# One rope product per q and k, sums in the rotation of three work banks, first maxima in two halves, early unread matmuls, and a new hand-written order

## The chip, the core and the metric

The kernel runs on one core of a Trainium2 chip. The core has five engines that run at the same time, each through its own list in order: TensorE (matmuls, PE; its weight loads are listed as PEld), VectorE (DVE), ScalarE (ACT), GpSimd (POOL) and SyncE (SP, which here only issues DMA transfers). They wait for each other on semaphores. The metric is the device time of one execution in microseconds, the median of several.

## What is computed

The input x is 4 sequences ("items") of 512 tokens with 128 features, in fp32. Three layers follow:

```python
x = x + 0.5 * ffn(layernorm(x))      # items 0..3 of the kernel
x = x + cosine_attention(layernorm(x))
x = x + 0.5 * ffn(layernorm(x))      # items 4..7 of the kernel
# ffn(x): x += mla(rmsnorm(x)); x += moe(rmsnorm(x))
# mla: q = x Wq; latent = layernorm(x Wdkv) * g + b; k = latent Wuk; v = latent Wuv
#      16 heads of 8; rope on q and k; causal softmax(q k / sqrt(8)) v; Wo
# rope: (x1, x2) -> (x1 cos - x2 sin, x1 sin + x2 cos), x1 and x2 the halves of a head
# moe: 4 experts 128 -> 512 -> 128, relu; the best expert by gate alone counts
```

## The kernel before, in words

Eight passes of the ffn are made, items 0 to 7 (items 4 to 7 are the four sequences after the middle attention). Every item is cut into small **events**, which belong to streams: "f" is the front (layer norm, transposes, latent, q, k, rope, and for items 4 to 7 the middle attention ahead of it), "m" the row maxima of the scores (20 units an item on L932 to L945), "s" the scores that are exponentiated (24 units), "p" the weighted sums of v (four groups of four heads), "c" the chain from the attention's output to the expert masks, and "e" the 16 pairs of HIDDEN and second, the expert matmuls. One string, MERGE (L117), says in which order the events of all streams follow each other. Each engine walks through this one order and does its own part of each event, so an engine waits in order and what stands behind a waiting instruction waits too.

**Banks.** PSUM, where matmuls write, has eight banks. Two pairs are the score tiles SC (taken in turns by the score and max units). Two are the work banks W, taken in turns by all events of kind "work" (`by_turns`, L142); one, A[0] ("accum"), belongs to the weighted sums, one, A[1] ("accum_y"), to the experts' output. A work event waits on TensorE until the bank's last user has read it out (L787).

**Rope.** q and k each have two weight matrices: the plain one and a turned one, whose halves are swapped, one of them negated. Two products Q and QR (K and KR) are made, DVE multiplies the first by cos into rope_a (L905), the second by sin into rope_b (L907), and adds them (L910). The result is split in three bf16 parts by DVE and ACT (split_q, split_k), and SP stores the parts to DRAM and loads them back, stacked, as qs and ks (`store_stack`, `load_stack`).

**Maxima.** The scores are first made by query on TensorE (`max_unit`), DVE takes each row's maximum (`maxima`, L929), splits its negative in three bf16 parts (`split_max`, event "nmax"), TensorE turns them (event T_NMAX), ACT copies them, and SP takes them by way of DRAM into three more rows of qs (`load_nmax`). Then the score units can run: matmul, exponential on ACT into pT (L505), the causal cut on POOL. An item's first score unit waits for these rows.

**Set-up.** Event "0" makes the k and v weights. Event "1" makes what the experts need of their biases and the split expert weights: DVE has 128x2048 operations and TensorE 64 matmuls (L589, L591), of one column and of 128 columns. In the order before, "1" stands behind the maxima of item 0, ahead of its first score unit.

Of the kernel before, what the change touches and what calls it, by code (L numbers as in the profile page):

```python
# [79 lines left out]
MAX_TILES = {"02": ((0, 0, 0), (2, 0, 128)), "3": ((3, 0, 0),), "1": ((1, 0, 0), (1, 1, 256))}  # L80
N_SCORE, N_MAX = 3 * NPAIR, len(MAX_UNITS)
# [9 lines left out]
FRONT = ("moments", "norm", "T_N", "LATENT", "zn", "Q", "QR", "split_q", "T_Z", "K", "KR", "split_k")  # L91
# [3 lines left out]
def events_of(stream, item):  # L95
# [22 lines left out]
ff0ffffffffffffffmmffmsmmfmmmmmfmffmmmmmmmmmmfmf1sssssssmmpsmsspmmspsmsmsmmpspmssmpssmmssmsmsmmpsmpm  # L118
mmpppmpfccssffssfcsssffsscfsscffpccpssffsspscfpseeseecsseesfspceemspemmeeemmppmmeecsspemmpmmeeemmemp
epmmeeemmeemcemmeecfmeesfeccfssffseesscsfsseffpccsspfscsfspffsecppssffeesseepssfffmmeesefmmpmeppsmff  # L120
fsmfesmfecmmppmefeffmecepmmfeemmcfmmeeceemmmeeeseefmeecfceecfeccfssffsseecsssfffsppefsecssfefffeseee
ssefeessceesspemmppsmffemmffsecsseemmefsffmsffffmmppmmppppmepmfmcfmmemfmeemmfeeeemeceeeesffssccfesse
efcssfscscfsscfpfepssffssppffeesseecssfeefssceeemmeepmemepsffmmppmmeememeemfpmmeessffffmsfffffmmppmc
eemepemmmcfffeeemceeeffsfsseceessfffscsefcfsspsccfscsfspfessppfecesseeeffsscffespmfmepmmpmsffssffepm
meeffsmfspmmppmempsmmeememeffceemmeemmmcfffmeecefeeefssffsessfssfsspcffespsffscfesspppcssceesspsscce
mmeppsmesemmecseesmemecemmpppmmeeepmmeeemmeeceemmcscmmeemeeeemmeeeecceeeccssecceesseesseecsseeesspps
seepssceesseessppsseepssppssepeecppepececeeeeeecceecceeecceeeeeeeceeeeeeeeceeeeeeeeceeeeeeeeeeeeee
# [3 lines left out]
def schedule():  # L131
    rest = {name: iter([e for item in range(N_ITEM) for e in events_of(name, item)]) for name in STREAMS}
    setup = {"0": ("setup", 0, 0), "1": ("setup", 1, 0)}
# [8 lines left out]
def by_turns(kinds):  # L142

    taken = [event for event in SCHEDULE if event[0] in kinds]
    return {event: (i % 2, i // 2 + 1) for i, event in enumerate(taken)}


WORK_AT = by_turns(("work",))
SCORE_AT = by_turns(("score", "max"))


def program(nc, x_in, out, w):
    ctx = ExitStack()
    with ctx:
        def sb(name, shape, dt=F32):
# [1013 lines left out]
```

## Time and profile before

| | |
|---|---|
| median of 3 runs | 690.87 us (690.38 to 694.11) |
| the profiled execution's own time | 686.81 us |
| its span, first to last instruction | 684.8 us |
| TensorE busy | 592.8 us (87%) |
| VectorE busy | 481.9 us (70%) |
| ScalarE busy | 328.9 us (48%) |
| GpSimd busy | 167.8 us (25%) |

The profile is of one execution. Its own time is 2.0 us longer than its span, and 4.06 us shorter than the median of the runs. Times in it count from the span's start. "Idle before" of a row is the idle time of the row's engine just before it, with the instruction that ended the idle time. The granted clock is a share of TensorE's full 2.4 GHz; 0.50 is its lower level, 1.2 GHz.

### The profile page before, as it was taken

Reading aid. Unit: us, or ns where it says so; the run is one execution under the profiler, and the core shown is the slowest. Engines: PE = TensorE matmul, PEld = TensorE weight load, DVE = VectorE, ACT = ScalarE, POOL = GpSimd, SP = SyncE. Lnnn points to the kernel's source line nnn. Section 1 sums busy time; section 2 is a strip of 40 time slices with the busy share of each in tenths; the row PEclk is TensorE's granted clock in tenths of the full one; section 3 lists DMA queues with packets and bytes.
Section 4 is the critical chain, followed back from the end, with each engine's and each line's share of the span. In section 5 each row is a group of like instructions: output and inputs, shape, how many; then the busy total and the mean of one; then the engine's idle time right before and its main releaser. Section 6 shows DMA issues by size and latency. Waiting matters only on the chain.

```text
span 684.8 us, 11184 instructions
## 1 busy us (share of the span) xinstructions
PE 592.8 (87%) x3778; PEld 302.8 (44%) x3778; DVE 481.9 (70%) x1879; ACT 328.9 (48%) x474; POOL 167.8 (25%) x328
## 2 busy tenths in 40 slices
PE   3354577678998989989899989999999989999997
PEld 1121342144445444644445444554446435644553
DVE  3579835677698779976798769987898679531321
ACT  1101133438634864267533863458534862497442
POOL 4010022235302430133302430054204420233200
PEclk9865566599999999999999999999999999999999
DMA  6451140002500350005300170005400340000000
GB/s 214 123 137 47 53 122 1 1 7 63 154 1 6 101 147 1 1 7 154 92 2 7 37 198 13 1 6 155 94 0 7 111 121 1 7 17 1 1 15 15
DMA packets 29744, 38.45 MB, mean 56 GB/s; under 512 B 3412, under 2 KB 25048, under 8 KB 29400
## 3 DMA queue, kind: packets, MB, share of 16 engines
q1 hardware_dynamic: 29688, 37.74, 19.8%
q8 instruction: 30, 0.49, 0.3%
q14 instruction: 26, 0.21, 0.1%
HBM read 22.66 MB, written 15.60 MB: 56 GB/s over the span
## 4 chain that ended last, share of the span: by engine, by line
PE 43%; DVE 6%; issue 2%; ACT 2%; DVEq 0%; ACTq 0%
PE accum_y L780 12%; PE accum L766 5%; PE work L611 3%; PE score L743 3%; PE work L598 3%; PE score L754 3%; PE work L613 3%; PE work L603 3%; PE work L612 3%; DVE junk L929 2%; PE work L620 2%; PE work L658 1%; ACT pT L505 1%; PE accum_y L778 1%; PE work L641 1%
## 5 line engine op out<-in xcount | busy, mean ns | idle before, releaser
L929 DVE CUSTOM_DVE_ANT_0 junk<-score,mask_q 128x384 bf16<-128x384 f32 (+3 forms) x512 | 216.8, 486 | 42.2 <-PE score L743 41.3
L505 ACT ACTIVATE pT<-score 128x1024 f32<-128x1024 f32 (+1 forms) x192 | 160.9, 881 | 62.2 <-PE score L754 61.1
L456 POOL TENSOR_SCALAR_AFFINE_SELECT pT<-pT 128x256 f32<-128x256 f32 x256 | 103.5, 425 | 260.5 <-ACT pT L505 259.8
L573 ACT ACTIVATE hid<-work,b 128x512 f32<-128x512 f32 x128 | 88.0, 689 | 129.9 <-PE work L613 128.5
L780 PE MATMUL accum_y<-hid,w 128*128 128x512 f32 x256 | 136.5, 616 | 0.1
L743 PE MATMUL score<-ks,qs 64*128 64x384 bf16 (+3 forms) x512 | 61.5, 327 | 28.6 <-DVE row_max L929 14.6
L611 PE MATMUL work<-xe,w 128*128 128x512 f32 x128 | 80.9, 632 | 0.3 <-DVE res L1016 0.2
L766 PE MATMUL accum<-pT,v 128*32 128x512 f32 (+3 forms) x1024 | 80.7, 459 | 0.0
L754 PE MATMUL score<-qs,ks 64*128 64x512 bf16 (+3 forms) x512 | 60.2, 308 | 13.6 <-ACT pT L505 8.3
L446 POOL TENSOR_TENSOR powout<-powin,half_pow 128x4 f32<-128x4 f32 (+1 forms) x24 | 29.5, 1228 | 137.5 <-DVE powin L875 92.4
L743 PEld LDWEIGHTS score<-ks,qs 64*128 64x128 bf16 x512 | 18.7, 96 | 81.5 <-issue 36.1
L780 PEld LDWEIGHTS accum_y<-hid,w 128*128 128x128 f32 x256 | 42.9, 190 | 20.2 <-issue 11.0
L613 PE MATMUL work<-xe,w 128*128 128x512 f32 x128 | 50.8, 396 | 0.0
L612 PE MATMUL work<-xe_low,w 128*128 128x512 f32 x128 | 50.6, 395 | 0.0
L754 PEld LDWEIGHTS score<-qs,ks 64*128 64x128 bf16 x512 | 18.8, 94 | 71.3 <-ACT pT L505 29.7
L766 PEld LDWEIGHTS accum<-pT,v 128*32 128x32 f32 x1024 | 29.9, 114 | 42.5 <-issue 39.6
L929 DVE DVE_READ_ACCUMULATOR2_ANT row_max<- 128x1 f32 x512 | 42.5, 83 | 0.0
L1007 DVE TENSOR_TENSOR xe<-n2T_high,work 128x512 fp32r<-128x512 f32 x32 | 21.9, 685 | 24.6 <-PE work L641 24.2
L527 ACT ACTIVATE oT_raw<-accum 128x512 f32<-128x512 f32 x32 | 19.0, 594 | 39.7 <-PE accum L766 39.7
L611 PEld LDWEIGHTS work<-xe,w 128*128 128x128 f32 x128 | 24.2, 189 | 28.7 <-issue 22.5
L612 PEld LDWEIGHTS work<-xe_low,w 128*128 128x128 f32 x128 | 24.4, 191 | 14.2 <-issue 13.8
L446 POOL TENSOR_TENSOR powout_b<-powin_b,half_pow 128x4 f32<-128x4 f32 x8 | 8.3, 1033 | 77.8 <-DVE powin_b L967 77.8
(145 smaller groups left out, 727.3 us busy)
## 6 DMA issues: line engine op xcount, KB each, us to landing
qs<-q_stack_d SPq DMA_DIRECT2D x32, 256.0 KB, 4.4
ks<-k_stack_d SPq DMA_DIRECT2D x32, 256.0 KB, 5.2
q_stack_d<-parts SPq DMA_DIRECT2D x8, 384.0 KB, 2.6
k_stack_d<-parts SPq DMA_DIRECT2D x8, 384.0 KB, 2.8
q_stack_d<-parts SPq DMA_DIRECT2D x8, 256.0 KB, 2.9
k_stack_d<-parts SPq DMA_DIRECT2D x8, 256.0 KB, 3.1
x_item<-in_x SPq DMA_DIRECT2D x4, 256.0 KB, 7.4
w<-in_W2T SPq DMA_DIRECT2D x1, 1024.0 KB
```

The source lines that it names most:

```text
L446: pool.tensor_tensor(dst[:, 0:cols], src[:, 0:cols], half_pow[:, 0:cols], ALU.pow).then_inc(given.sem, 1)
L456: ins = pool.affine_select(out=tile, in_=tile, compare_op=ALU.is_ge, fill=0.0, base=0, pattern=[[0, 2], [1, P]], channel_multiplier=-1)
L505: nc.scalar.activation(pT[:, g % 2, half:half + 2, first:last], SC[i][:, :, 0:last - first], ACT.Exp, scale=SCALE).then_inc(sc_free[i].sem, 1)
L573: nc.scalar.activation(hid[:, c % 4, :], W[i][:, :], ACT.Relu, bias=b1[:, c:c + 1])\
L611: pe.matmul(bank[:, :], high, x_high, start=True, stop=False)
L612: pe.matmul(bank[:, :], high, x_low, start=False, stop=False)
L613: return pe.matmul(bank[:, :], low, x_high, start=False, stop=True)
L743: last = pe.matmul(SC[i][:, j, to:to + cols], qs[item % 2][head(j), p, qt * P:cols], ks[item % 2][head(j), p, 0:cols], start=True, stop=True)
L754: last = pe.matmul(SC[i][:, j, at:at + T - q0], ks[item % 2][head(j), p, q0:q0 + P], qs[item % 2][head(j), p, q0:T], start=True, stop=True)
L766: last = pe.matmul(A[0][32 * j:32 * j + 32, q0:T], v[:, kt, 4 * g + j, :], pT[:, g % 2, j, at:at + T - q0], start=(i == 0), stop=(i == NT ...
L780: pe.matmul(A[1][:, :], w2[:, c, :], hid[:, c % 4, :], start=(c == 0), stop=(c == NCH - 1))\
L929: ins = V_.tensor_tensor_reduce(junk[:, i, spare:spare + cols], SC[i][:, j, to:to + cols], mask_q[:, T - cols:T], 1.0, -3e38, ALU.add, ALU ...
```

## The change

- The turned weights go, and with them the products QR and KR. The rope on DVE now multiplies the one product by cos over all 128 partitions, and by sin in two instructions of 64 partitions each, which write to the other half's partitions; the sine table's upper half is negated once, in the set-up.
- The bank "accum" becomes a third work bank. A weighted sum is now a work event (SUM0 to SUM3) and takes its bank by turns with all the others; the same holds for the two set-up events.
- For item 0 the maxima are cut in two: after 10 of the 20 units come a split (nmax), a turning (T_NMAX10) and a trip by way of DRAM for the first four pairs of heads, after the other 10 a second one. Score units 0 to 11 of item 0 wait for the first, units 12 to 23 for the second.
- 100 matmuls of 128x512 bf16, which nobody reads, go into accum_y (event "w"). By their places in the new order 58 stand ahead of the first max unit (9 ahead of the event LATENT_W, 20 ahead of T_Z, 8 ahead of K, 15 ahead of split_k, 6 ahead of OWN), 37 between it and score unit 0 of item 1, five after that.
- The order is a new one. Event "1" (now OWN) stands ahead of the first max unit; item 1's front stands behind item 0's first maxima; all 20 max units of item 1 stand behind the last score unit of item 0, where before they were mixed with its score units; T_N2 and LOGIT of item 0 and T_N and LATENT of item 2 stand ahead of score unit 0 of item 1, where before they stood behind it. The last events (HIDDEN and second of item 7, turn_y, T_Y) are the same.

The core of the diff (lines that only follow from these, and the rest of the order, are left out):

```diff
+N_WARM = 100
...
-FRONT = ("moments", "norm", "T_N", "LATENT", "zn", "Q", "QR", "split_q", "T_Z", "K", "KR", "split_k")
+FRONT = ("moments", "norm", "T_N", "LATENT", "zn", "Q", "split_q", "T_Z", "K", "split_k")
...
-        names = (*(("max", m) for m in range(N_MAX)), "nmax", "T_NMAX")
+        cuts = (0, N_MAX // 2, N_MAX) if item == 0 else (0, N_MAX)
+        names = [x for a, z in zip(cuts, cuts[1:]) for x in (*(("max", m) for m in range(a, z)), ("nmax", z), f"T_NMAX{z}")]
...
-        names = [x for g in range(NG) for x in (("sum", g), ("out", g), f"T_OUT{g}")]
+        names = [x for g in range(NG) for x in (f"SUM{g}", f"T_OUT{g}")]
...
-ff0ffffffffffffffmmffmsmmfmmmmmfmffmmmmmmmmmmfmf1sssssssmmpsmsspmmspsmsmsmmpspmssmpssmmssmsmsmmpsmpm
+wwwwwwwwwff0fffffwwwwwwwwwwwwwwwwwwwwfwwwwwwwwfswwwwwwwwwwwwwwwfwwwwww1mmmmmmmmmmmfmmmmmmfssmfmsfsmw
+mssmmsffswwmssffpssfsswwwswpfwswspfswwsspswsspsmpmmpmmsmwwwwwmmmwpwmwwwwwwwwmmmcmmmmmmmmcfwwwmwwfwww
...
-def by_turns(kinds):
+def by_turns(kinds, banks):
 
     taken = [event for event in SCHEDULE if event[0] in kinds]
-    return {event: (i % 2, i // 2 + 1) for i, event in enumerate(taken)}
+    return {event: (i % banks, i // banks + 1) for i, event in enumerate(taken)}
-WORK_AT = by_turns(("work",))
-SCORE_AT = by_turns(("score", "max"))
+WORK_AT = by_turns(("work",), 3)
+SCORE_AT = by_turns(("score", "max"), 2)
...
-        W = [ctx.enter_context(nc.psum_tensor(f"work{i}", [P, 512], F32)) for i in range(2)]
-        A = [ctx.enter_context(nc.psum_tensor(name, [P, 512], F32)) for name in ("accum", "accum_y")]
+        W = [ctx.enter_context(nc.psum_tensor(f"work{i}", [P, 512], F32)) for i in range(3)]
+        accum_y = ctx.enter_context(nc.psum_tensor("accum_y", [P, 512], F32))
...
-            def load_nmax(item):
-                sp.wait_ge(*read_out(item, "T_NMAX"))
-                sp.wait_ge(*nmax_loaded.at(item, 0))
+            def load_nmax(item, last):
+                pairs = pairs_of(item, last)
+                use = item + (last == N_MAX)
+                sp.wait_ge(*read_out(item, f"T_NMAX{last}"))
+                sp.wait_ge(*nmax_loaded.at(use, 0))
                 sp.dma_start(nmax_d, nmaxT[:, :]).then_inc(nmax_stored.sem, 16)
...
-                    act.wait_ge(*sum_full.at(item, k + 1))
-                    if k >= 2 or item:
-                        act.wait_ge(*filled(*((item, f"T_OUT{k - 2}") if k >= 2 else (item - 1, f"T_OUT{k + 2}"))))
-                    nc.scalar.activation(oT_raw[:, k % 2, :], A[0][:, :], ACT.Copy).then_inc(sum_free.sem, 1)
+                elif k.startswith("SUM"):
+                    g = int(k[3:])
+                    if g >= 2 or item:
+                        act.wait_ge(*(filled(item, f"T_OUT{g - 2}") if g >= 2 else filled(item - 1, f"T_OUT{g + 2}")))
+                    copy(item, k, oT_raw[:, g % 2, :], whole)
...
+            def weighted_sum(g):
+                def emit(bank):
+                    for i, (kt, (at, q0)) in enumerate(KT_AT.items()):
+                        for j in range(4):
+                            last = pe.matmul(bank[32 * j:32 * j + 32, q0:T], v[:, kt, 4 * g + j, :],
+                                             pT[:, g % 2, j, at:at + T - q0], start=(i == 0), stop=(i == NT - 1))
...
+            def warm(n):
+                if n == 0:
+                    pe.wait_ge(setup_pool, 2)
+                pe.matmul(accum_y[:, :], ident_b[:, :], mask_q[:, :], start=True, stop=True)
...
-                    if k == 0:
-                        pe.wait_ge(*nmax_loaded.at(item, nmax_loaded.per))
+                    if k == 0 or k == N_SCORE // 2 and item == 0:
+                        pe.wait_ge(*nmax_loaded.at(item + (k > 0 or item > 0), nmax_loaded.per))
                     score_unit(item, k)
...
+                V_.tensor_scalar(sin[P // 2:, :], sin[P // 2:, :], -1.0, None, ALU.mult)
...
-                for m in (wq, wk):
-                    V_.tensor_scalar(m[:, 1, 0:P // 2], m[:, 0, P // 2:P], -1.0, None, ALU.mult)
-                    last = V_.tensor_copy(m[:, 1, P // 2:P], m[:, 0, 0:P // 2])
...
-                if name in "QK":
-                    V_.tensor_tensor(rope_a[:, :], W[i][:, :], cos[:, :], ALU.mult).then_inc(w_free[i].sem, 1)
-                    return
-                V_.tensor_tensor(rope_b[:, :], W[i][:, :], sin[:, :], ALU.mult).then_inc(w_free[i].sem, 1)
+                V_.tensor_tensor(rope_a[:, :], W[i][:, :], cos[:, :], ALU.mult)
+                for half in range(2):
+                    h0, h1 = 64 * half, 64 - 64 * half
+                    ins = V_.tensor_tensor(rope_b[h1:h1 + 64, :], W[i][h0:h0 + 64, :], sin[h0:h0 + 64, :], ALU.mult)
+                ins.then_inc(w_free[i].sem, 1)
                 dve.wait_ge(*read_out(item, name))
                 V_.tensor_tensor(rope_a[:, :], rope_a[:, :], rope_b[:, :], ALU.add).then_inc(qk_ready[s].sem, 1)
```

## Rows read from the trace of the kernel before

**Rows 1.** The page, busy time of each engine (share of span, instructions).

```profile
PE 592.8 (87%) x3778; PEld 302.8 (44%) x3778; DVE 481.9 (70%) x1879; ACT 328.9 (48%) x474; POOL 167.8 (25%) x328
```

**Rows 2.** The windows view: length, then busy us of each engine, clock.

```profile
51.00:76.00 25.00, 13.18 (x54) 3.48 (x54) 23.41 (x104) 1.74 (x3) 0.00 (x0) 0.53 0.10 32
76.00:94.00 18.00, 13.37 (x66) 10.88 (x67) 10.60 (x16) 1.85 (x3) 0.00 (x0) 0.51 0.54 146
94.00:144.00 50.00, 35.01 (x273) 11.33 (x272) 29.75 (x139) 22.70 (x28) 12.59 (x32) 0.73 0.04 8
...
150.50:684.80 534.30, 504.98 (x3292) 263.35 (x3292) 386.10 (x1477) 294.48 (x427) 142.78 (x267) 1.00 0.18 49
```

**Rows 3.** Groups by line and shape on TensorE, from 150.5 us on.

```profile
L603 PE MATMUL work<-znT,wk 128*128 128x512 f32 x24 | 12.5, 623 | 1.6 <-ACT znT L491 1.4
...
L598 PE MATMUL work<-ident,n 128*128 128x128 f32 x56 | 9.0, 283 | 4.3 <-DVE n L974 2.9 <-DVE zn L864 0.8 <-DVE n L864 0.6
```

**Rows 4.** Timeline of item 0: K products, rope, split, stack, first maxima.

```profile
25.16 3.65 PE L603 MATMUL work<-znT,wk 128*128 128x512 f32 x4 [3.44 <-ACT znT L491]
...
29.71 0.69 DVE L910 TENSOR_TENSOR rope_a<-rope_a,rope_b 128x512 f32<-128x512 f32 x1
...
32.55 0.69 DVE L918 TENSOR_TENSOR parts<-rope_b,parts 128x512 bf16<-128x512 f32 x1 [0.69 <-ACT parts L515]
...
42.03 1.03 PE L743 MATMUL score<-ks,qs 64*128 64x128 bf16 x6 [0.57 <-issue]
```

**Rows 5.** Timeline of TensorE: K and KR later in the span.

```profile
164.20 1.96 PE L603 MATMUL work<-znT,wk 128*128 128x512 f32 x4
```

**Rows 6.** Groups by line and shape on VectorE, whole span.

```profile
L864 DVE TENSOR_SCALAR u<-x_item,mv,powout 128x128 f32<-128x128 f32 x32 | 12.0, 448 | 0.0
...
L907 DVE TENSOR_TENSOR rope_b<-work,sin 128x512 f32<-128x512 f32 x16 | 11.0, 690 | 7.9 <-PE work L603 7.7
...
L955 DVE TENSOR_TENSOR o<-work,recip 128x128 f32<-128x128 f32 x32 | 9.3, 292 | 1.1
...
L817 DVE TENSOR_SCALAR lat_affine<-ident,lng 64x64 f32<-64x64 f32 x1 | 0.2, 240 | 0.0
L819 DVE TENSOR_SCALAR wdkv<-wdkv,n1w 128x64 f32<-128x64 f32 x1 | 0.2, 235 | 0.0
```

**Rows 7.** Timeline of the experts' set-up and the first score units.

```profile
80.59 0.17 DVE L833 TENSOR_SCALAR relu_b<-b 128x16 f32<-128x16 f32 x1
...
81.24 6.99 PE L589 MATMUL accum_y<-relu_b,w 128*128 128x1 f32 x32 [4.13 <-DVE relu_b_by_e L836]
...
94.34 0.61 PE L754 MATMUL score<-qs,ks 64*128 64x512 bf16 x6
...
94.77 5.87 ACT L505 ACTIVATE pT<-score 128x1024 f32<-128x1024 f32 x7 [14.82 <-PE score L754]
```

**Rows 8.** Timeline of VectorE: two pairs' maxima, two last units, the split.

```profile
67.36 0.29 DVE L929 CUSTOM_DVE_ANT_0 junk<-score,mask_q 128x128 bf16<-128x128 f32 x1
...
72.56 0.42 DVE L929 CUSTOM_DVE_ANT_0 junk<-score,mask_q 128x256 bf16<-128x256 f32 x1
...
75.50 0.19 DVE L938 TENSOR_SCALAR nmax_parts<-row_max 128x64 bf16<-128x64 f32 x1
```

**Rows 9.** Timeline of TensorE: sums, last turned maxima, first score of item 1.

```profile
141.06 2.36 PE L766 MATMUL accum<-pT,v 128*32 128x512 f32 x32
143.96 0.40 PE L627 MATMUL work<-ident_b,nmax_parts 128*128 128x128 bf16 x4 [0.54 <-DVE nmax_parts L942]
...
150.53 0.39 PE L754 MATMUL score<-qs,ks 64*128 64x512 bf16 x2 [1.29 <-DMA qs<-nmax_d]
```

**Rows 10.** Timeline of TensorE: neighbouring 512-column passes at full clock.

```profile
171.16 0.40 PE L612 MATMUL work<-xe_low,w 128*128 128x512 f32 x1
171.40 0.40 PE L613 MATMUL work<-xe,w 128*128 128x512 f32 x1
```

**Rows 11.** Groups on ScalarE: the copy of a weighted sum.

```profile
L527 ACT ACTIVATE oT_raw<-accum 128x512 f32<-128x512 f32 x32 | 19.0, 594 | 39.7 <-PE accum L766 39.7
```

More of the change, by code:

```diff
@@ L132, in schedule @@
     rest = {name: iter([e for item in range(N_ITEM) for e in events_of(name, item)]) for name in STREAMS}
-    setup = {"0": ("setup", 0, 0), "1": ("setup", 1, 0)}
+    rest["w"] = iter([("warm", n, 0) for n in range(N_WARM)])
+    setup = {"0": ("work", "LATENT_W", 0), "1": ("work", "OWN", 0)}
     out = [setup[x] if x in setup else next(rest[x]) for x in "".join(MERGE.split())]
@@ L319, in read_out, with pairs_of @@
             return w_free[i].at(0, k)
+        def pairs_of(item, last):
+            return slice(0 if last < N_MAX or item else NHALF, NHALF if last < N_MAX else NPAIR)
         def bank_of(item, name):
@@ L408, in _ @@
                     load_stack(item, 1, 1)
-                elif k == "T_NMAX":
-                    load_nmax(item)
+                elif what == "work" and k.startswith("T_NMAX"):
+                    load_nmax(item, int(k[6:]))
                 elif k == "T_Y":
@@ L500, in exponential @@
                 if unit % 6 == 0 and (item or g > 1):
-                    act.wait_ge(*sum_full.at(item, g - 1))
+                    act.wait_ge(*(filled(item, f"SUM{g - 2}") if g > 1 else filled(item - 1, f"SUM{g + 2}")))
                 i, k = scores(item, "score", unit)
@@ L548, in _ @@
                     if item:
-                        act.wait_ge(*sum_full.at(item, 0))
+                        act.wait_ge(*filled(item - 1, f"SUM{NG - 1}"))
                     else:
@@ L701, in stage @@
                     g = int(name[5:])
-                    pe.wait_ge(*sum_free.at(item, g + 1))
+                    pe.wait_ge(*read_out(item, f"SUM{g}"))
                     return transposes(lambda t: oT_raw[:, g % 2, t * P:(t + 1) * P])
@@ L756, in score_unit @@
                 last.then_inc(sc_full[i].sem, 1)
-            def weighted_sum(item, g):
-                pe.wait_ge(*causal.at(item, 6 * g + 6))
-                pe.wait_ge(*sum_free.at(item, g))
-                if item == g == 0:
-                    pe.wait_ge(setup_dve, 4)
-                for i, (kt, (at, q0)) in enumerate(KT_AT.items()):
-                    for j in range(4):
-                        last = pe.matmul(A[0][32 * j:32 * j + 32, q0:T], v[:, kt, 4 * g + j, :],
-                                         pT[:, g % 2, j, at:at + T - q0], start=(i == 0), stop=(i == NT - 1))
-                last.then_inc(sum_full.sem, 1)
             def second(item, c):
@@ L1069, in run @@
             def run(what, k, item):
-                if what == "setup":
-                    (setup_latent, setup_experts)[k]()
+                if k == "LATENT_W":
+                    setup_latent()
+                elif k == "OWN":
+                    setup_experts()
                 elif what == "mid_moments":
```

147 lines of the change are left out of this document (77 added, 70 removed).

## The prediction, made before the changed kernel was run

> **What bounds the kernel now.** I read the page first. TensorE is busy 87% of the span and VectorE 70% [rows 1], so TensorE is the bound on average. The windows view shows that the average mixes two parts. From 150.5 us on, where score unit 0 of item 1 starts [rows 9], TensorE is busy 504.98 of 534.3 us at full clock and idle for 29.3; VectorE has 386.1 of work there, 72% [rows 2]. In that part a microsecond of TensorE work taken away is a microsecond won, and VectorE has room. Before 150.5 us TensorE waits. Item 0 has to go through front, stack, maxima, turned maxima and scores one after the other. In 51 to 76 us VectorE takes maxima 94% of the time, TensorE is half idle and its clock is at 0.53 on average, near the lower level. In 94 to 144 us, where score units of item 0 and max units of item 1 alternate, no engine is full and the mean clock is 0.73 [rows 2]. So I ask two questions: how much earlier does the long part begin, and how much less TensorE work is in it?
>
> **How much earlier: item 0 up to its first maxima.** The last K step before: products K and KR take 3.65 us at the lower clock [rows 4]; two such products at full clock take 1.96, so one is 0.98 [rows 5]. After the change one product comes at 25.16, and VectorE needs cos, two sine multiplies and the add. A multiply takes 0.69 [rows 6]. No row shows a 64-partition multiply of 512 columns; below, half of 0.69; above, 0.69. A 64x64 operation took 0.240 us and a 128x64 one 0.235 [rows 6]: columns set the time, so I take 0.69 each. With 0.1 of waits that is 25.16 + 0.98 + 4 x 0.69 + 0.1 = 29.0, against 29.71 + 0.69 = 30.4 before [rows 4]: 1.4 us won. If the 9 matmuls issued from the end of the set-up's memsets on bring the full clock, the latent and Q products in front are shorter too; between 0 and 1.8 us, I take 1.0, with the new sine scaling (at most a multiply's 0.69) in it. So the split ends near 33.24 - 2.4 = 30.8. From there to the first max unit the trip by way of DRAM took 42.03 - 33.24 = 8.8 [rows 4]; SP's list has the same transfers in this place. That gives 39.6.
>
> OWN now lies in this trip. VectorE's first part takes 0.65 (80.59 to 81.24), then TensorE's 64 matmuls took 13.1 at the lower clock (81.24 to 94.34) [rows 7]; at full clock they would be half, 6.6. From 30.8 that ends at 38.1 or 44.6, and the first max unit stands behind it on TensorE. The first is hidden by the trip, the second costs 5.0. The 21 unread matmuls just ahead may start it at full clock, but before the clock stood at 0.51 from 76 to 94 us although TensorE ran these matmuls back to back for most of it [rows 2, 7], so I take 41.0 for the first max unit. VectorE's long operations of OWN run beside the same wait. The 13.1 us no longer stand ahead of the first score unit.
>
> The 58 unread matmuls ahead: a 512-column pass at full clock starts 0.24 us after its neighbour (171.16, 171.40) [rows 10], the nearest row to a bf16 one. All 58 are 14 us, at half clock 28, and they lie in waits: 9 before the weights are there, 20 while ScalarE is at two casts that stand ahead of the copy that K needs, 21 behind the last product of item 0's front. At half clock throughout, up to 4 us would lie on the chain; I take none and keep 4 for the range.
>
> **From the first maxima to item 1's first score.** Two pairs of heads take 72.56 - 67.36 = 5.2 us on VectorE, the two last units of a half 75.50 - 72.56 = 2.9, the split, four operations of which the first has 0.19, 0.8 [rows 8]. A half is 2 x 5.2 + 2.9 = 13.3, so the first split ends at 41.0 + 13.3 + 0.8 = 55.1. From turning the maxima to the score matmul that they release it took 150.53 - 143.96 = 6.6 [rows 9]: score unit 0 starts near 61.7, 32.6 earlier than the 94.34 before [rows 7]. VectorE has the second half's 13.3, the split, and item 1's norm: eight operations of at most 0.448 [rows 6], 3.6, and its statistics, an estimate of nearly as much, together 6.6. So the second split ends near 75.8 and, a trip of 6.6 and some tenths in ScalarE's list later, units 12 to 23 may start at 83. Twelve units on ScalarE go by at 5.87 / 7 = 0.84 [rows 7], 10.1; two sums stand between (2.36 each at full clock [rows 9]), of which ScalarE's two-bank lead hides part; I add 3.4. So item 1's maxima start at 96.5. They now run alone: two halves, 26.6, three divisions of two operations of 0.292 [rows 6] and the split make 29.2, then the trip of 6.6 [rows 8, 9]: score unit 0 of item 1 at about 132.3. Before it was 150.5. **18.2 us won**, with bounds of 12 (OWN and the sums at the lower clock) and 24 (first max unit at 39.6, divisions and second trip hidden).
>
> The cover for the 37 unread matmuls here is item 1's maxima: VectorE sets their end. Without cover they would cost 37 x 0.24 = 8.9.
>
> **How much less work after it.** Items 2 to 7 lose QR and KR. K and KR of these items take 12.5 us [rows 3], Q and QR, of the same size, as much, and half of both goes: 12.5. Ahead of the mark move T_N and T_N2 (56 matmuls in 14 such events take 9.0 [rows 3], 0.64 each) and LATENT and LOGIT, with twice as many matmuls each and fewer columns (at most 1.28, I take 1.0): 3.3. Behind it stand five unread matmuls, 1.2. The 504.98 becomes 490.4. **14.6 us won** if the 29.3 us of idle stay; that is the value I take. The rope's 12 further multiplies bring VectorE 8.3, to 394 of 519, 76%: hidden; if VectorE had no room, 8.3 would show. The last events are the same, so the end stays as it is.
>
> A third work bank against one bank for sums: ScalarE waited 39.7 us in all for sums to be filled [rows 11]; that is the reader waiting, and no row shows TensorE waiting for a work bank. The gain is between 0 and half of the idle time, 15 us; I take 0. The loss is the first rival below.
>
> The sum: 684.8 - 18.2 - 14.6 = 652.0 of span. The profiled execution's own time was 686.81, 2.0 above its span, which gives 654.0; the median of the runs is 4.06 above that execution, so I forecast **658 us** for the median.
>
> **The rivals.** *A bank held by a sum* (slower). The rotation is fixed, so TensorE's third work event after a SUM waits until ScalarE has copied it (0.594 [rows 11]), and ScalarE works in order: with two exponentials of 0.84 in front the bank is free 2.3 us after the sum. Where two small work events follow, TensorE and everything behind it stand. At 1.0 us lost for each of 32 sums the gain of 33 is gone; at the full 1.3 for each: 658 + 41.6 = 700. Against it: the order puts score units, HIDDEN and second between most of them. Chance 0.05.
>
> *The clock wavers in the long part*, as it did at 0.73 in 94 to 144 us [rows 2], since banks go round in threes: 490 / 0.73 = 671 in place of 490, 839 us. Against it stands a clock of 1.00 over 534.3 us with two banks going round [rows 2]. The Trainium skill, "TensorE: Matmul & The Clock Gate", section "A second HAM failure mode: psum-queue depth-cycling", says that cycling through PSUM banks can leave small idle times that make the clock swing between its levels; by that rule this part would be slower, and the trace of the kernel before disagrees. Chance 0.02.
>
> *Only the products count.* The early order gives nothing, since OWN, the sums and the trips run at the lower clock and TensorE waits in other places: 690.87 - 14.6 = 676, between 668 and 684. Chance 0.16.
>
> *Idle falls too.* With three banks the 29.3 halves: 658 - 15 = 643. Chance 0.14.
>
> *No change*: VectorE's added work and new waits take back what the products give, within 0.5% (3.5 us, about what a measurement of this kernel can tell) of 690.87. Chance 0.04.
>
> The forecast, 650 to 667, has 0.59. From the cases: faster 0.89, same 0.04, slower 0.07. The range takes in the third and fourth rival: 641 to 676.
>
> **What would show it.** Right: first max unit near 40 to 42 us, score unit 0 of item 0 near 62, of item 1 near 132; QR and KR gone and TensorE busy near 490 from there on; 64x512 multiplies of 0.69. Wrong: OWN's matmuls at the lower clock beyond 42 us; TensorE idle after SUM events with a ScalarE releaser; VectorE as the releaser of many TensorE waits; TensorE running unread matmuls while a transpose or a score unit is ready.

## The result, and the profile after

The changed kernel took 682.51 us, the median of 6 runs (680.06 to 692.48), against 691.94 of the kernel before beside it: a ratio of 0.9861 with a 95% interval of 0.9824 to 0.9899. Two repeats gave 0.9936 (0.9906 to 0.9965) and 0.9875 (0.9819 to 0.9931). So it is faster by 0.6 to 1.4%, where 4.8% was forecast: 658 us, with a range of 641 to 676. The first profiled execution of the changed kernel was a disturbed one, so the rows below are those of the first repeat, `again`: span 683.1 us, its own time 684.82. That is 2.4 us below the median of `again`, as the profile before was 4.06 below its own, so a microsecond or two between the two traces says nothing.

The page of `again`, busy time of each engine, which answers to [rows 1]:

```profile
PE 599.0 (88%) x3843; PEld 307.2 (45%) x3850; DVE 493.7 (72%) x1896; ACT 326.5 (48%) x475; POOL 166.6 (24%) x328
```

The windows view of `again` (as [rows 2]; score unit 0 of item 1 now starts at 139.73):

```profile
139.70:683.10 543.40, 501.70 (x3249) 261.51 (x3250) 389.27 (x1468) 291.49 (x425) 138.25 (x264) 0.97 0.18 49
...
140.00:150.00 10.00, 8.54 (x38) 2.34 (x34) 6.87 (x18) 7.31 (x10) 4.26 (x10) 0.57 0.00 0
...
243.00:251.00 8.00, 7.75 (x64) 3.87 (x61) 5.90 (x26) 2.91 (x4) 0.41 (x1) 0.79 0.36 84
...
400.00:408.00 8.00, 7.98 (x68) 4.08 (x69) 5.79 (x26) 2.14 (x3) 0.77 (x2) 0.79 0.40 91
...
449.00:460.00 11.00, 10.94 (x44) 6.82 (x45) 4.79 (x23) 5.97 (x8) 4.00 (x9) 0.54 0.00 0
```

Groups by line and shape of `again` in the long part, from 139.73 us on (as [rows 3]; QR and KR are gone, the K products are 12 matmuls where they were 24):

```profile
L604 PE MATMUL work<-ident,n 128*128 128x128 f32 x48 | 8.0, 292 | 2.8 <-DVE n L994 2.8
...
L609 PE MATMUL work<-znT,wk 128*128 128x512 f32 x12 | 6.6, 631 | 0.9 <-ACT znT L501 0.9
```

The timeline of `again`: K and the rope, OWN's matmuls, first max unit, score unit 0 of item 0, first max unit of item 1, its turned maxima, the wait ahead of T_N2, LATENT and LOGIT, and its first score unit (these answer to [rows 4, 7, 9]), then three late waits:

```profile
24.05 1.02 PE L609 MATMUL work<-znT,wk 128*128 128x512 f32 x2
...
25.88 1.39 DVE L924 TENSOR_TENSOR rope_b<-work,sin 64x512 f32<-64x512 f32 x2
...
31.39 3.73 PE L595 MATMUL work<-relu_b,w 128*128 128x1 f32 x32 [0.90 <-DVE relu_b_by_e L852]
35.05 5.32 PE L597 MATMUL work<-w,relu_b_by_e 128*4 128x128 f32 x32
40.31 0.61 PE L769 MATMUL score<-ks,qs 64*128 64x128 bf16 x6
...
61.82 0.61 PE L780 MATMUL score<-qs,ks 64*128 64x512 bf16 x2 [0.70 <-DVE row_max L946]
...
99.15 0.39 PE L769 MATMUL score<-ks,qs 64*128 64x128 bf16 x4 [1.97 <-issue]
...
130.71 0.61 PE L633 MATMUL work<-ident_b,nmax_parts 128*128 128x128 bf16 x4
...
136.75 0.66 PE L604 MATMUL work<-ident,n 128*128 128x128 f32 x4 [1.70 <-DVE n L994]
137.24 1.00 PE L626 MATMUL work<-wdkv,nT 128*128 128x64 f32 x8
138.09 1.71 PE L626 MATMUL work<-gate,n2T 128*128 128x4 f32 x8
139.73 1.04 PE L780 MATMUL score<-qs,ks 64*128 64x512 bf16 x6
...
242.72 0.39 PE L769 MATMUL score<-ks,qs 64*128 64x128 bf16 x4 [3.80 <-DMA ks<-k_stack_d]
...
399.96 0.61 PE L769 MATMUL score<-ks,qs 64*128 64x128 bf16 x6 [3.25 <-issue]
...
449.06 1.12 PE L604 MATMUL work<-ident,n 128*128 128x128 f32 x4 [2.03 <-DVE n L994]
449.97 1.81 PE L626 MATMUL work<-wdkv,nT 128*128 128x64 f32 x8
```

Waits of TensorE by releaser in the long part (total us, times, longest), first in the kernel before, from 150.53 us on:

```profile
PE score L743 <- issue: 10.5, 6, 3.2
PE score L754 <- ACT pT L505: 3.6, 6, 1.0
PE work L598 <- DVE n L974: 2.9, 2, 1.8
...
PE work L598 <- DVE xe_low L1008: 0.5, 1, 0.5
PE work L627 <- DVE n L1061: 0.4, 1, 0.4
```

and then in `again`, from 139.73 us on:

```profile
PE score L769 <- issue: 9.1, 4, 3.2
PE score L769 <- DMA ks<-k_stack_d: 4.8, 2, 3.8
PE score L780 <- ACT pT L515: 4.1, 13, 0.6
PE work L633 <- DVE nmax_parts L962: 4.0, 4, 1.2
PE score L769 <- DVE row_max L946: 3.5, 9, 0.7
PE work L604 <- DVE n L994: 2.8, 3, 2.0
```

What to see. The start of the first score unit of item 0 is where it was forecast, at 61.82. The start of item 1's is at 139.73 and not at 132.3. Then the long part, which was to become 14.6 us shorter, becomes 9.1 us longer (543.4 after, 534.3 before). For the table I add up, over windows of 2 us, busy time times one minus the granted clock; what is left of the busy time is the work at full clock.

| long part, us | length | idle | lost to the clock | work at full clock |
|---|---|---|---|---|
| before, from 150.5 | 534.3 | 29.3 | 1.7 | 503.3 |
| `again`, from 139.7 | 543.4 | 41.7 | 12.3 | 489.4 |

So 13.9 us of TensorE's work did go, as foreseen. Idle time took back 12.4 and the clock 10.6. Of the idle, 3.4 us is at the first max units of an item, where TensorE waits for the stack (9.1 + 4.8 against 10.5; where the profile says "issue" it names no releaser, and in the code these units wait for both stacks). Another 3.6 is at the turned maxima (4.0 against 0.4), and 3.5 at max units waiting for VectorE, of which before has no row of 0.2 us or more. Waits at score units for ScalarE are 4.1 us here and were 3.6. Of the 12.3 us lost to the clock 4.2 are lost at the very start, where the granted clock is 0.57 over 140 to 150 us, behind the wait of 1.70 us for VectorE at 136.75. The rest is behind the three late waits: 0.79 over 8 us after the wait of 3.80 us at 242.72, 0.79 at 400 to 408 us after the one of 3.25, and 0.54 at 449 to 460 us, where TensorE is busy 10.94 of 11 us, after one of 2.03.

### The profile page after: what moved, and what is told of

Read it like the earlier page. It is cut to its first block, busy times and chain, and to the rows that moved or that the text cites. A ratio compares the mean times of both kernels' runs of the same rounds, so it can differ in the third digit from the quotient of the medians.

```text
span 690.7 us, 11324 instructions
## 1 busy us (share of the span) xinstructions
PE 606.5 (88%) x3850; PEld 310.2 (45%) x3850; DVE 493.6 (71%) x1896; ACT 326.7 (47%) x475; POOL 167.2 (24%) x328
## 4 chain that ended last, share of the span: by engine, by line
PE 46%; DVE 38%; ACT 7%; issue 5%; POOL 2%; DMA 2%; SPq 0%; DVEq 0%; ACTq 0%; POOLq 0%
DVE junk L946 21%; PE accum_y L794 10%; PE work L674 6%; ACT pT L515 4%; PE score L780 4%; PE work L617 3%; PE work L604 3%; PE work L626 3%; PE work L609 3%; PE score L769 3%; PE work L619 3%; PE work L618 3%; PE accum_y L801 2%; DVE rope_b L924 1%; DMA ks<-k_stack_d 1%
## 5 line engine op out<-in xcount | busy, mean ns | idle before, releaser
L515 ACT ACTIVATE pT<-score 128x1024 f32<-128x1024 f32 (+1 forms) x192 | 160.7, 885 | 34.3 <-PE score L780 33.6
L617 PE MATMUL work<-xe,w 128*128 128x512 f32 x128 | 83.3, 651 | 1.0 <-DVE res L1036 0.5
L674 PE MATMUL work<-pT,v 128*32 128x512 f32 (+3 forms) x1024 | 79.9, 455 | 0.7 <-POOL pT L466 0.5
L780 PE MATMUL score<-qs,ks 64*128 64x512 bf16 (+3 forms) x512 | 63.5, 320 | 10.1 <-ACT pT L515 5.2
L619 PE MATMUL work<-xe,w 128*128 128x512 f32 x128 | 51.2, 400 | 0.0
L780 PEld LDWEIGHTS score<-qs,ks 64*128 64x128 bf16 x512 | 19.2, 96 | 69.5 <-issue 31.2
L674 PEld LDWEIGHTS work<-pT,v 128*32 128x32 f32 x1024 | 30.1, 113 | 42.0 <-issue 38.9
L501 ACT ACTIVATE oT_raw<-work 128x512 f32<-128x512 f32 x32 | 19.1, 598 | 57.6 <-PE work L674 57.6
L801 PE MATMUL accum_y<-mask_q,ident_b 128*128 128x512 bf16 x100 | 30.0, 436 | 5.9 <-POOL mask_q L450 5.9
```

The source lines that it names most:

```text
L515: nc.scalar.activation(pT[:, g % 2, half:half + 2, first:last], SC[i][:, :, 0:last - first], ACT.Exp, scale=SCALE).then_inc(sc_free[i].sem, 1)
L617: pe.matmul(bank[:, :], high, x_high, start=True, stop=False)
L619: return pe.matmul(bank[:, :], low, x_high, start=False, stop=True)
L674: last = pe.matmul(bank[32 * j:32 * j + 32, q0:T], v[:, kt, 4 * g + j, :], pT[:, g % 2, j, at:at + T - q0], start=(i == 0), stop=(i == NT ...
L780: last = pe.matmul(SC[i][:, j, at:at + T - q0], ks[item % 2][head(j), p, q0:q0 + P], qs[item % 2][head(j), p, q0:T], start=True, stop=True)
L801: pe.matmul(accum_y[:, :], ident_b[:, :], mask_q[:, :], start=True, stop=True)
```

## The experiments

The theories that the expectations speak of: A, the waits for the stack and the clock behind them take the gain; B, the rotation of three banks holds TensorE; C, the unread matmuls hold it up; D, the new order gives the early gain back later; E, VectorE's added multiply is in chains that TensorE waits for; F, ScalarE's earlier copy of a sum delays its exponentials; G, the removed products are worth their TensorE time; H, TensorE's work does not set the length of the long part.

### The new kernel with one thing undone

`again` is the changed kernel as it is.

> The changed kernel once more, nothing altered. It is the base of the runs beside it. In its first profile the long part (from score unit 0 of item 1 on) had six stretches with the clock at 0.50 that together lost 18.5 us, four of them right behind a wait of 2.4 to 3.7 us ahead of the first max unit of an item. Theory A (this wait, and the clock that falls behind it, took the gain back): time 678 to 684, and in an undisturbed profile the waits at the first max units are there again, 1 to 4 us each, with fewer stretches at the lower clock. Theory B (the rotation of three banks holds TensorE): waits on work banks of 20 us in all.

It gave 687.18 us, ratio 0.9936, above the 678 to 684 expected. The changed kernel's place against the experiments is therefore known to about half a per cent only; I compare with 0.9861 to 0.9936. The runs up to `rope_1mul` were made on the chip of `again`, those from `mix` on on the chip of `again_b` (0.9875); against the changed kernel on the same chip a difference is sharper, and I give it where it matters.

`fill`: unread matmuls in the wait for the stack.

```diff
+                if unit == 0 and item >= 2:
+                    for _ in range(16):
+                        pe.matmul(SC[i][:, 0, :], ident_b[:, :], mask_q[:, :], start=True, stop=True)
                 if unit in (0, N_MAX // 2):
```

> The changed kernel, and ahead of the wait for the stack at the first max unit of items 2 to 7 sixteen unread matmuls of 128x512 bf16 into the score bank that this unit fills next. They cost 16 x 0.215 = 3.4 us an item where nothing waits, 20.6 us in six items, and are free where TensorE waits anyway. Theory A: no stretch at the lower clock behind the first max units; if the clock was the larger part of the loss the time falls or stays (676 to 683) in spite of the added matmuls; if the wait alone was the loss, the time is 681 plus what the 20.6 us stand out over the 16 us of waits, 684 to 688. Theory B: 681 + 20 = 701, since nothing of the bank waits is touched.

0.9949 (0.9913 to 0.9985), 688.71 us. Idle of the long part fell from 41.7 to 27.7 us and the busy time rose by 18.4; the time did not move. The waits are real, but 18.4 us of added TensorE work, 2.7% of the time, cost 0.1% against `again` (0.9% against the first measurement). No low-clock stretch is left behind the filled waits; the 11.0 us that the clock still takes are 7.5 at the start of the long part and 3.4 behind the wait for VectorE that `again` has at 449.06. What sets the end of these stretches is elsewhere.

`early_front`: T_N to split_k of items 2 to 7 stand five events earlier in MERGE, so that the stacks are there in time.

> The changed kernel with another order: the front events of items 2 to 7 from the transpose of the normed input to split_k stand five other events earlier, some 3 us of TensorE work. Nothing else is altered, and no work is added or taken. Theory A: the waits ahead of the first max units go from 16 us in all to under 5, the clock stays up there, and the time falls by 8 to 15 us, to 667 to 674. Theory B or any theory in which the work itself grew: no change, 679 to 684.

1.0298 (1.0259 to 1.0338), 712.8 us. The expectation, 667 to 674, was missed by 39 us. All waits for the stack were gone, and TensorE now waited 21.2 us for score banks that ScalarE had not read ("score L780 <- ACT pT L515: 21.2"); in all it idled for 55.3 us from 140 us on, and lost 28.2 to the clock. So A is right that TensorE waits there, but taking these waits away, by filling them or by this order, does not bring the gain back.

`no_warm` and `new_late`:

```diff
-N_WARM = 100
+N_WARM = 0
```

```diff
 # new_late, on ScalarE: a sum's copy is held back until the next work event or 3 exponentials
+                if what == "work" or held and held[0][2] == 3:
+                    release()
...
-                    copy(item, k, oT_raw[:, g % 2, :], whole)
+                    held.append([item, k, 0])
```

> The changed kernel without the 100 unread matmuls; all else as it is. Theory A (they lie in waits and keep the clock up): the first max unit comes 2 to 4 us later, the early stretches are at 0.50 as in the kernel before, and the time rises by 3 to 8 us to 690 to 695. Theory C (they hold up TensorE): the time falls by 3 us or more, to 684 or less.

> The changed kernel, with one thing altered on ScalarE alone: it makes the copy of a sum up to three exponentials later, at the latest ahead of its next work event (31 exponentials in all move ahead of 32 copies). Theory F: ScalarE's wait for sums falls from 48 us in the long part to under 25, TensorE's idle time by 5 to 10, and the time to 677 to 682 against 687 for the changed kernel on this chip. Theory E: no change, 685 to 689.

`no_warm` 0.9994 (0.9961 to 1.0026), `new_late` 0.9949 (0.9911 to 0.9988). Without the unread matmuls the kernel is slower by 0.6% or more (0.6 against `again`) and score unit 0 of item 1 starts at 143.92: C falls. The later copy brings nothing: F falls.

### One part alone, in the order of before

`old_order` has the new rope and the three banks in the order of before without QR, KR and the sums' copies, with no unread matmuls, uncut maxima and OWN in its old place. `rope_only` is the kernel before with the new rope alone, `banks_only` the kernel before with the three banks alone.

```diff
 # rope_only
-FRONT = (... "Q", "QR", "split_q", "T_Z", "K", "KR", "split_k")
+FRONT = (... "Q", "split_q", "T_Z", "K", "split_k")
 # banks_only
-        W = [... for i in range(2)]
+        W = [... for i in range(3)]
```

> The parts without the new order: one rope product each and three work banks as in the changed kernel, but the order of the kernel before (the events QR, KR and the copies of the sums struck out, sums at the place where they were), no unread matmuls, the maxima of item 0 in one piece, the experts' set-up back behind them. Theory A: 16 products of 0.98 go, but the first max units wait for stacks that come as late as before, so of 15.7 us less than half comes out: 683 to 688 against 691 for the kernel before. Theory D (the parts are good and the new order gives it back): 675 to 677. Theory B (the banks): slower than before, 693 or more.

> The kernel before with the one-product rope alone: two work banks, a bank of its own for the sums, the copy of a sum on ScalarE where it was, the old order without QR and KR. Theory F (the copy of the sum: as a work event it stands on ScalarE's list right behind the sum, where before up to six exponentials stood between, so ScalarE waits for the sum and the score units wait for ScalarE): without that move the removed products come out, 677 to 681 against 691.9. Theory E (VectorE, with one more multiply a rope, and the chains through it take the products' gain): 688 to 692, and TensorE's idle time in the long part grows by about 10 us.

> The kernel before with the bank change alone: three work banks, sums and set-up as work events, the copy of a sum right behind it on ScalarE; rope with two products and the order of the events as before. Theory F: slower, by the 10 to 14 us that ScalarE's wait for sums grew by, 699 to 706. Theory E: no change, 690 to 694. Theory B (the rotation holds TensorE): slower, with TensorE's waits put down to the readers of work banks.

`old_order` 0.9991 (0.9961 to 1.0022), `rope_only` 1.0095 (1.0065 to 1.0125), `banks_only` 0.9937 (0.9909 to 0.9964). None of the three came out at a time that was expected of it. Three banks help in this order, and in `again` TensorE's waits at all work events together are 13 us, where B asked for 20 at the banks alone, so B falls. The new rope alone makes the kernel slower although 16 products are gone. The windows view of the long part, `banks_only` and then `old_order`:

```profile
148.21:686.20 537.99, 506.44 (x3293) 264.65 (x3292) 386.56 (x1480) 294.54 (x428) 142.32 (x267) 0.99 0.18 49
```

```profile
153.15:688.00 534.85, 495.48 (x3268) 260.21 (x3268) 394.09 (x1488) 293.52 (x427) 144.62 (x267) 0.99 0.18 49
```

TensorE is busy 11 us less in the second, and the part is 3 us shorter. Its idle time is 39.4 against 31.6, and the waits of `old_order` say where it went:

```profile
PE score L779 <- ACT pT L514: 9.8, 20, 1.0
PE score L768 <- issue: 6.7, 5, 2.0
PE work L616 <- DVE xe_low L1027: 4.1, 3, 2.6
```

TensorE comes earlier to score banks that ScalarE's exponentials still read: 9.8 us where the kernel before had 3.6 and `banks_only` 4.5. That is 5.3 of the 7.8 us by which the idle time grew.

### The products and the multiply apart

In three kernels one sine multiply over 128 partitions takes the place of the two over 64, which leaves out the exchange of the halves; `new_2prod` is the changed kernel with QR and KR back.

```diff
-                for half in range(2):
-                    h0, h1 = 64 * half, 64 - 64 * half
-                    ins = V_.tensor_tensor(rope_b[h1:h1 + 64, :], W[i][h0:h0 + 64, :], sin[h0:h0 + 64, :], ALU.mult)
-                ins.then_inc(w_free[i].sem, 1)
+                V_.tensor_tensor(rope_b[:, :], W[i][:, :], sin[:, :], ALU.mult).then_inc(w_free[i].sem, 1)
```

> The changed kernel with the rope of the kernel before: QR and KR are computed again, each as the next event behind its Q or K, and VectorE multiplies Q and QR from two banks. Order, three banks, early maxima and unread matmuls stay. Theory that the rope's further multiply on VectorE costs more than the products give (E): a few us better than the unchanged new kernel, 680 to 684 us, ratio 0.983 to 0.990, as banks_only was 5 us better than old_order. Rival that the products are worth their TensorE time in the new order (G): 12 to 14 us of TensorE work come back, about 698 to 701, ratio 1.010 to 1.014. The rope makes no difference: 687, ratio 0.994.

> The changed kernel with one sine multiply over all 128 partitions in place of the two over 64, so that the turned copy doesn't exchange the halves (that part of the rope is left out). All else is unchanged, TensorE computes the same products as in the new kernel. Theory E: 16 multiplies of 0.69 us less, 11 us of VectorE work off the chains that end in the stacks: 676 to 683 us, ratio 0.978 to 0.987. Rival that the multiply lies beside TensorE's work and that order and clock alone ate the gain: 687, ratio 0.994, no difference from the unchanged one.

> old_order (order of before, three banks, rope from one product) with the same single sine multiply; the exchange of halves is left out. Theory E: 676 to 684 us, ratio 0.977 to 0.989, so better than banks_only (0.9937) by what the products give and better than old_order (0.9991). Rival that the product's removal frees no time whatever VectorE does (TensorE was waiting for the next thing in the chain anyway): 690 to 691, ratio 0.998 to 1.000.

> rope_only (the kernel before with the rope from one product, two banks, order of before) with the same single sine multiply; the exchange of halves is left out. Theory E: 684 to 689 us, ratio 0.990 to 0.998, against 1.0095 of rope_only. Rival that the work bank is held too long by the rope, which with two banks still holds it for two multiplies and not for one: 692 to 694, ratio 1.002 to 1.006. The multiply has nothing to do with it: 696, ratio 1.0095.

`new_2prod` 0.9990 (0.9953 to 1.0027), `new_1mul` 0.9851 (0.9800 to 0.9902), `old_1mul` 0.9979 (0.9944 to 1.0013), `rope_1mul` 0.9943 (0.9909 to 0.9977). With two banks the multiply costs 1.5% (`rope_only` against `rope_1mul`), as much as the 11 us it takes on VectorE. With three banks in the order of before it costs nothing that can be told (0.9991 against 0.9979). With two banks E holds, with three in this order it doesn't: `rope_only` has TensorE waits that end on the rope's multiply (1.2, 1.2 and 0.6 us, "DVE rope_b L903"); `old_order`, with a third bank, has two of 0.6 and 0.5. That a third bank takes the cost away points to the work bank, which is held for one multiply longer, more than to VectorE's load; the waits seen are 3.0 of some 10 us. And without the added multiply the removed products gave -0.6% with two banks (`rope_1mul`) and +0.4% with three (`old_1mul` against `banks_only`), where the prediction's 12.5 us would be 1.8%. In the new order QR and KR cost 0.5 to 1.3%. There the two parts can be told apart: `new_2prod` and `new_1mul` have the same multiplies on VectorE and differ by the 16 products, some 16 us, and they are 1.4% apart (0.8 to 2.0), 9.6 us; against `again`, `new_1mul` is 0.85% (0.3 to 1.4), 5.9 us, better. So in the new order the products gave about 10 us and the added multiply took about 6 of them: G and E hold there, each for a part.

### What a microsecond of each engine is worth

`mix` has the changed kernel's order up to score unit 0 of item 1 and the order of before from there on; `mix_2prod` is the same with the rope of before. `pe_plus` and `dve_plus` add work to the changed kernel that nobody reads.

```diff
 # pe_plus, and the same for K
-                    return product(wq[:, :], nT[:, :])
+                    return twice(product(wq[:, :], nT[:, :]))
 # dve_plus
                 V_.tensor_tensor(rope_a[:, :], W[i][:, :], cos[:, :], ALU.mult)
+                V_.tensor_tensor(rope_c[:, :], W[i][:, :], sin[:, :], ALU.mult)
```

> The order of the changed kernel up to score unit 0 of item 1 (early experts' set-up, first maxima in two halves, 95 unread matmuls), and from there on the order of before without QR, KR and the sums' copies, as in old_order; three banks, rope from one product. Theory that the new order gives the early gain back in the long part (D): score unit 0 of item 1 at about 140 us as in again, and the rest as long as in old_order (531.4 us to the last matmul): 140 + 531 to 535 + 3.4 + 2 makes 676 to 681 us, ratio 0.978 to 0.985. Rival that the early gain is eaten whatever the order, because the same engines have the same work left: 686 to 691, ratio 0.993 to 0.999.

> The same mixed order with the two-product rope of the kernel before, so QR and KR are computed. Theory that the removed products free nothing in the order of before (there the long part took 530.8 us with them in the kernel before, 534.5 in banks_only, 531.4 and 534.8 without them): 676 to 681 us, no more than 0.4% from mix. The step of the prediction, that a microsecond of TensorE work is a microsecond of time: 12 us above mix, 688 to 693, ratio 0.997 to 1.003.

> The changed kernel with each product Q and K computed twice into the same bank, the second over the first: 16 products, some 12.5 us of TensorE work more in the long part, and nothing else. The step of the prediction: 699 to 701 us, ratio 1.010 to 1.014. Theory that TensorE's work does not set the end and its idle time takes up what is added (H): 687 to 692, ratio 0.994 to 1.001.

> The changed kernel with one further multiply of 0.69 us over 128 partitions on VectorE in every rope, into a tile that nobody reads: 16 of them, 11 us of VectorE work, and nothing else. The step of the prediction that VectorE's multiplies lie beside TensorE's work: 687, ratio 0.994. Theory E, VectorE's chain from a product to the stack and to the maxima shows in the time: 691 to 698, ratio 0.999 to 1.010.

`mix` 0.9860 (0.9808 to 0.9913), `mix_2prod` 0.9842 (0.9795 to 0.9889), `pe_plus` 1.0036 (1.0002 to 1.0070), `dve_plus` 0.9991 (0.9955 to 1.0027). The long part of `mix`, then of `mix_2prod`:

```profile
142.98:683.80 540.82, 497.38 (x3245) 258.26 (x3244) 390.19 (x1469) 293.19 (x425) 141.85 (x264) 0.98 0.18 49
```

```profile
139.97:680.40 540.43, 507.39 (x3269) 262.68 (x3268) 381.48 (x1458) 293.41 (x425) 139.41 (x264) 0.98 0.18 49
```

Ten microseconds of TensorE more, and the same length. The waits for ScalarE, first of `mix` and then of `mix_2prod`, differ as before:

```profile
PE score L780 <- ACT pT L515: 11.1, 22, 1.0
```

```profile
PE score L782 <- ACT pT L515: 5.6, 12, 1.0
```

This row separates all eight kernels whose long part has the order of before. With two products it is 3.6 (before), 4.5 (`banks_only`) and 5.6 us (`mix_2prod`). With one it is 8.0 (`rope_1mul`), 8.4 (`rope_only`), 9.2 (`old_1mul`), 9.8 (`old_order`) and 11.1 (`mix`). Their long parts last 534.3 to 540.8 us whether TensorE has 488 or 503 us of work at full clock. H holds for that order, but for the 0.6% that `rope_1mul` won.

In the new order it does not hold, or for a small part. The long part of `pe_plus` and the waits in it:

```profile
145.57:696.80 551.23, 512.01 (x3274) 266.33 (x3273) 389.13 (x1469) 292.19 (x425) 139.33 (x264) 0.98 0.17 48
```

```profile
PE score L786 <- ACT pT L515: 4.5, 12, 0.6
PE work L633 <- DVE nmax_parts L968: 4.0, 4, 1.2
PE score L775 <- DVE row_max L952: 3.6, 9, 0.7
```

TensorE is busy 10.3 us more than in `again`, the clock takes about the same (12.6 against 12.3), and the part is 7.8 us longer; the idle time gives only 2.5. (This execution was 3.3 us above the median of its kernel, that of `again` 2.4 below.) The waits for VectorE at the turned maxima and the max units (4.0 and 3.6) are those of `again`, with the products' work put back; in `mix` the first has no row of 0.2 us or more and the second is 0.4. They come with the order, then, and not with the removed products. The chain of work that ended last, as shares of the span, in `again` and in `mix`:

```profile
PE 45%; DVE 38%; ACT 7%; issue 5%; POOL 2%; DMA 2%; SPq 0%; DVEq 0%; ACTq 0%; POOLq 0%
```

```profile
PE 61%; DVE 25%; ACT 7%; issue 4%; POOL 2%; DMA 1%; SPq 0%; DVEq 0%; ACTq 0%; POOLq 0%
```

The row maxima alone are 21% of the span in the first chain and 11% in the second. In times, `pe_plus` adds 16 products, some 16 us by the 1.02 us of K's product, and takes 0.0100 to 0.0175 more of 692, 7 to 12 us (11 against `again_b`); `dve_plus` adds 11 us and takes 4 to 9 (8 against `again_b`).

Of theory D less can be said. `mix` lies between its two forecasts. Its score unit 0 of item 1 starts 10.2 us earlier than that of `old_order`, and that of `mix_2prod` 8.2 us earlier than that of `banks_only`; the kernels are 1.3% (9 us) and 0.65 to 0.95% (4.5 to 6.6 us) faster. So most of the early gain seems to reach the end in the order of before, but these pairs are from two chips, between which the changed kernel itself differs by 0.6%. The late part of the new order brings nothing over that of before that can be told (`mix` 0.9860, the changed kernel 0.9861 to 0.9936).

The last two runs put `mix_2prod` beside the changed kernel.

> mix_2prod once more, beside the unchanged new kernel on the same chip, to tell whether it is the better of the two. Theory H: 679 to 684 us, 3 to 7 us below again_b. Rival: the two are alike within 0.4%.

> The changed kernel unchanged, third measurement: 683 to 688 us, ratio 0.988 to 0.995, and 3 to 7 us above mix_2prod_b by theory H.

`mix_2prod_b` 681.97 us, 0.9872 (0.9821 to 0.9922), `again_b` 685.54 us, 0.9875 (0.9819 to 0.9931). `mix_2prod` is faster than the kernel before; that it beats the changed one is not shown.

## Why the prediction was wrong

**The step that failed** is in the first paragraph: "In that part a microsecond of TensorE work taken away is a microsecond won, and VectorE has room." It was read from a busy share of 94.5% in the order of before, and it was carried over to a new order together with that order's 29.3 us of idle and its clock of 1.00. The runs show this in its place.

In the order of before, the work goes and the time stays. One product in place of two takes 10 to 11 us from TensorE and leaves the length as it is, and half of the freed time is seen again as waiting for ScalarE to free a score bank. The length stays too where no multiply is added (-0.6 and +0.4%). As these runs read, TensorE was full there because the order had put work where it would have waited. The prediction asked of every added piece what hides it, and of the removed products it did not ask what they were hiding.

In the new order TensorE's work does count, 9.6 us for the 16 products, but the other two things fail. VectorE has no room: the added multiply takes back 5.9 us, and VectorE is on the last chain for 38% of the span. And the idle time does not stay: 7.1 of the 12.4 us by which it grew are waits for VectorE at maxima that now stand by themselves, and another 3.4 are waits for the stack. Twelve of the 16 products and multiplies lie in the long part; at these prices they explain about 10 of its missing 23.7 us (12.5 less 7.2, and 4.4; an estimate from the differences between `new_2prod`, `new_1mul` and `again`). The rest goes with the order and the clock.

**Less work after 150 us.** The term was right as work (13.9 us gone, 14.6 forecast), and its condition, "if the 29.3 us of idle stay", was false: 41.7, with the clock on top.

**The rope's multiplies.** 0.69 us each for 64 partitions, as taken (1.39 for two). "Hidden" is right with three banks in the order of before, and wrong with two, where the price stated for a VectorE without room, 8.3 us, shows and more: 1.5%, or 10 us. In the new order, where the prediction said hidden too, taking the second multiply out won 5.9 us, and 11 us of added VectorE work cost 4 to 9.

**How much earlier.** 10.8 us where 18.2 was the term and 12 its lower bound. The first max unit at 40.31 (41.0, chosen between the two bounds for OWN; OWN ends where it starts) and score unit 0 of item 0 at 61.82 (61.7) were right. Item 1's first max unit came at 99.15 in place of 96.5; from there to its turned maxima it took 31.6, not 29.2; and from there to the score unit 9.0, not 6.6, because T_N2, LATENT and LOGIT stand between in the new order: T_N2 waited until 136.75 for VectorE's norm (1.70 us), and the three then took 3.0 us, the eight matmuls of LOGIT alone 1.71. These moved events were counted as a saving of the long part, not as something that stands ahead of its first unit.

**The clock.** The rival gave 839 us for a clock of 0.73 throughout. It was 0.97, which cost 12.3 us, 10.6 more than before. The rule named there, of the Trainium skill's "TensorE: Matmul & The Clock Gate", section "A second HAM failure mode: psum-queue depth-cycling", lets small idle times from cycling through banks make the clock swing. The number of banks does not show it: with three, the long part lost 4.6 us to the clock in `banks_only`, 3.3 in `old_order` and 10.0 in `old_1mul`; with two, 1.7 before, 4.8 in `rope_only` and 9.2 in `rope_1mul`. In `again` the low stretches stand behind single waits of 1.7 to 3.8 us. The 1.7 us of the kernel before, from which the prediction took a clock of 1.00, is the least of all these executions, so a part of the 10.6 may be chance.

**A third bank.** Taken at 0, it is worth 0.6% in the order of before (`banks_only`). *A bank held by a sum* did not come about. *No change*, with chance 0.04, came nearest in its mechanism, "VectorE's added work and new waits take back what the products give". *Only the products count*, 668 to 684, takes in the measured 682.51, but by luck: it gave nothing to the early order and 14.6 us to the products, and the trace has 10.8 us won early and a long part that is longer.

The two terms account for the span: 7.4 us missed early and 23.7 in the long part are the 31.1 between 652.0 and 683.1.

What stays open: what sets the length of the long part, which is nearly the same in `again` (543.4) and `mix` (540.8) with different waits in it, and how much would be won without the low-clock stretches. `fill` had none left behind the waits for the stack, and its time was that of `again`. The 0.75% between measurements of the same changed kernel is as large as several of the differences sought, so single pairs above within half a per cent bear little.

## What to carry to other kernels

A busy share near 95% does not say that an engine sets the time when its order was filled by hand: before you count removed work as won, ask what the engine would have waited for in its place, and look for the releaser that stands ready (here the exponentials that hold the score banks). Do not carry a trace's idle time and clock over to a new order. Price a microsecond of each engine by adding one that nobody reads; it is one run. Here one of TensorE cost about 0.7 us beside the products (`pe_plus`) and next to nothing in the waits for the stack (`fill`), one of VectorE about 0.7 (`dve_plus`). Give each part of a change a run by itself, since here one part won 0.6% and another lost up to 1%.

## What the runs showed of the hardware

The granted clock can stay low while TensorE works: at 449 to 460 us of `again` it was 0.54, near the lower of the two levels, 1.2 GHz, with TensorE busy 10.94 of 11 us, behind a wait of 2.03 us. Behind the wait of 1.70 us at 136.75 it was 0.57 over 140 to 150 us. In `early_front`, with more waits, the mean over the execution was 0.911, against 0.936 in `again`. I had expected the clock to cost nothing once TensorE was full.

A multiply of 512 fp32 columns over 64 partitions took as long on VectorE as one over 128: 0.69 us each, 1.39 for the two. Cutting an operation by partitions, as the exchange of the halves does here, doubled its time.
